# Router logits with the router weights stationary in four column groups, instead of the tokens stationary and the router weights moving

## The chip, the cores and the metric

The kernel runs on one Trainium2 chip, on all 8 of its cores, each of which works on 2048 of the 16384 tokens with no exchange between them. The metric is the device time in microseconds (us) of the slowest core, from the start of the program to its end.

## What is computed

The reference is one layer of a model with width 1024: gated linear attention with 16 heads, a residual and a layer norm, then a mixture of experts with a residual and a layer norm.

```
q, k = elu(x Wq^T / 8) + 1, elu(x Wk^T) + 1;   v = x Wv^T;   g = sigmoid(x Wg^T + bg)
S_t = g_t S_(t-1) + k_t v_t^T per head;         y_t = q_t S_t
x1 = layernorm(x + y Wo^T)
logits = x1 Wr^T + rb                           # 8 experts
cw = the two largest of sigmoid(logits), the rest 0
out = layernorm(x1 + shared(x1) + sum over e of cw_e expert_e(x1))
```

The change is about the line of the logits. Wr is 8 x 1024, and the product is made in float32, since it decides which experts a token goes to.

## The kernel before

**Stages.** A core first runs over the 2048 tokens ahead of its own, to get the state S at its start (TensorE at L511, L505, L524). Then comes the attention loop over its own 16 tiles of 128 tokens (iterations i = 0 to 15), then the shared expert's first eight tiles, the blocks of routed tokens (gathered rows of x1 and gathered expert weights, L736 and L747), and at the end the shared expert's other half with the second layer norm.

**One iteration of the attention loop on TensorE**, in its order: two halves of the k product (L505); the first half of the q product; the transposes of x1 of tile i - 2 (`x1_transpose`, L599); the second half of q; in every fourth iteration (i % 4 == 2) two float32 products of gate sums (`cumulate`, L585 and L586); the logits of tile i - 2 (`logits`, L606); the transposes of k (L659); the first half of the v product (L505); the transposes of q (L667), which wait for both halves of the gated q; the second half of v; in some iterations gates or the ranks (`ranks`, L612, L613) of the router; the scores (L690, L692); the output projection of tile i - 1 in two halves of eight matmuls (`oproj`, L624); the state product (L524); the two parts of y (L709, L719).

**The logits before.** x1 of a tile, 128 tokens x 1024, is transposed on TensorE in float32 into banks 6 and 7. ScalarE copies it out in two halves to `x1tf` (`x1t_evac`, L914), 8 pieces of 128 features x 128 tokens. For each piece the tokens are the stationary operand and the 8 columns of the router weights move; the eight products add up in 8 columns of bank 5, one row for each token:

```
for k in range(8):
    mm = te.matmul(bank(5, 0, 8), x1tf[:, k * 128:(k + 1) * 128], wrt[:, k * 8:(k + 1) * 8], ...)
mm.then_inc(s_lgmm, 1)
```

VectorE adds the bias (`add_rb`, L1144) into `lgw`, and its semaphore `s_lg` lets TensorE write bank 5 again. After four tiles ScalarE takes an exponential of `lgw` (`route_exp`, L326), VectorE makes the mask of the two largest (`route_mask`, L1164 to L1183), TensorE the ranks within the tile group (L612, L613), and VectorE reads and adds them up (`route_rank`, `route_run`).

**What else hangs on it.** Each engine works in the order of its own program, and semaphores tie the engines together. VectorE in an iteration: layer norm of x1 (`apply_ln`, L1125), feature map and gate of k (L1132, L1134), the bfloat16 copy of x1 transposed (`xbt_copy`, L1138), feature map and gate of q (L1132, L1134), in every fourth iteration the gate differences (`main_d`, L1112 and L1114), the bias add (L1144), the copy of k transposed (L1235), in every fourth iteration the route mask, the four masked copies of the scores (L1242), the residual and its statistics (`residual`, L1151, L1154, L1158), the state (L1208 to L1213). ScalarE: the state in bfloat16 (L918), the inverse deviation (L897, L899), the exponentials and relus of k (L857, L858), two copies of x1 (L906, L914), the exponentials and relus of q, the copies of v (L955) and of q transposed (L953), of y (L923). The last two tiles lie outside the loop: `x1_transpose(14)`, `logits(14)` and `oproj(15)` directly behind it, then `x1_transpose(15)` in the shared expert's second step (it == 1) and `logits(15)` in the third (it == 2). POOL issues the large loads, SP the others; neither waits for the logits or the router before the expert blocks.

Of the kernel before, what the change touches and what calls it, by code (L numbers as in the profile page):

```python
# [17 lines left out]
D = 1024  # L18
# [6 lines left out]
EPS = 1e-5  # L25
# [48 lines left out]
def build_program():  # L74
# [53 lines left out]
    lgw = sb("lgw", 32)  # L128
    rex = sb("rex", 32)
# [97 lines left out]
    def sem(name):  # L227
        return stack.enter_context(nc.semaphore(name))

    with stack:  # L230
# [37 lines left out]
            sem(n) for n in ("ln_stats", "ln_rstd", "x1", "x1b", "x1t_mm", "x1t_f", "x1t_b", "lg_mm", "lg"))  # L268
        s_re, s_mask, s_rkmm, s_rkrd = (
# [229 lines left out]
        def _(te):  # L499
# [103 lines left out]
            def logits(i):  # L603
                te.wait_ge(s_x1tf, 2 * i + 2)
                for k in range(8):
                    mm = te.matmul(bank(5, 0, 8), x1tf[:, k * 128:(k + 1) * 128], wrt[:, k * 8:(k + 1) * 8],  # L606
                                   start=(k == 0), stop=(k == 7))
                mm.then_inc(s_lgmm, 1)
# [6 lines left out]
            def oproj(i):  # L615
                te.wait_ge(s_ye, 2 * i + 2)
                for h in range(2):
                    te.wait_ge(s_wo[h], 16)
                    if h == 0 and i + 1 < NT:
                        te.wait_ge(s_qr, 2 * (i + 1) + 2)  # L620
                    elif i + 1 < NT:
                        te.wait_ge(s_vev, 2 * (i + 1) + 1)
                    for k in range(8):
                        mm = te.matmul(pbank(i + 1, 6 + h), ytb[:, k * 128:(k + 1) * 128],  # L624
                                       wo[h][:, k * 512:(k + 1) * 512], start=(k == 0), stop=(k == 7))
                    mm.then_inc(s_omm, 1)
# [4 lines left out]
            for i in range(NT):  # L631
# [39 lines left out]
                if i >= 2:  # L671
                    te.wait_ge(s_lg, i - 1)
# [28 lines left out]
                if j == 2 and g >= 1:  # L701
                    te.wait_ge(s_rkrd, g)
                state(khat[:], vtok, 5, s_smm)
# [84 lines left out]
            for it in range(16):  # L788
                if it == 0:
                    te.wait_ge(s_xbt, 8)  # L790
                gate_up(0, it, 2 * it, 512, shrhs(0), 2)
                if it == 1:
                    x1_transpose(15)
                if it == 2:
                    te.wait_ge(s_lg, 15)
                    logits(15)
                if it == 4:
                    te.wait_ge(s_lg, 16)
                    ranks(3)
# [37 lines left out]
        def _(sc):  # L837
# [70 lines left out]
            def x1t_evac(i):  # L908
                sc.wait_ge(s_x1t, i + 1)
                if i > 0:  # L910
                    sc.wait_ge(s_lgmm, i)
                    sc.wait_ge(s_xbt, i)
                for h in range(2):
                    sc.activation(x1tf[:, h * 512:(h + 1) * 512], bank(6 + h), AF.Copy).then_inc(s_x1tf, 1)  # L914
# [102 lines left out]
        def _(ve):  # L1017
# [88 lines left out]
            def main_d(g):  # L1106
                ve.wait_ge(s_cs_mm, g + 1)
                if g > 0:
                    ve.wait_ge(s_gek, g)
                    ve.wait_ge(s_lgmm, 4 * (g - 1) + 1)  # L1110
# [28 lines left out]

            def add_rb(i):  # L1140
# [5 lines left out]
            def residual(i):  # L1146
                ve.wait_ge(s_xr[i % 3], 16 * (i // 3 + 1))
                for h in range(2):
                    ve.wait_ge(s_omm, 2 * i + h + 1)
# [66 lines left out]
            for i in range(NT):  # L1216
# [15 lines left out]
                if i >= 2:  # L1232
                    add_rb(i - 2)
# [24 lines left out]
            add_rb(14)  # L1258
# [179 lines left out]
            for it in range(16):  # L1438
# [6 lines left out]
                if it == 2:  # L1445
                    add_rb(15)
# [106 lines left out]
for _n, _w in (("idf", 128), ("trif", 128), ("sufx", 128), ("onesf", 128), ("wrt", 64), ("wga", 128), ("bgb", 64),  # L1553
# [18 lines left out]
def _consts(sel, wg, bg, wr, rb):  # L1572
# [6 lines left out]
    def tiles(wt):  # L1579
# [6 lines left out]
        wrt=tiles(wr.T), wga=tiles(wg.T), bgb=row(np.tile(bg, 4)), rbb=row(rb), sel=one * sel, eps=one * EPS,  # L1586
# [51 lines left out]
```

## Time and profile before

| | |
|---|---|
| median of 3 runs | 1797.2 us (1796.62 to 1805.1) |
| the profiled execution's own time | 1804.15 us |
| its span on the slowest core (core 5) | 1802.6 us |
| spans of the 8 cores | 1748.5 to 1802.6 us |
| TensorE, matmuls / weight loads busy | 1650.2 us / 1059.0 us |
| VectorE / ScalarE / POOL busy | 666.9 us / 421.0 us / 249.3 us |
| granted TensorE clock, mean on core 5 | 0.971 |

All durations come from the one profiled execution, on core 5. PE is TensorE's matmuls, PEld its weight loads, DVE VectorE, ACT ScalarE. A float32 matmul of two passes stands as two matmuls in the trace, so the 8 matmuls of a tile's logits are 16 records. A matmul is recorded with its latency, so a row of several spans a bit more than the time until the next one starts. The granted clock is 1.00 at 2.4 GHz and 0.50 at 1.2 GHz.

### The profile page before, as it was taken

How to read it: one execution, taken by the hardware profiler on the slowest of the kernel's cores; microseconds unless marked ns; L12 is line 12 of the kernel's file. 1: busy time of each engine (PE TensorE's matmuls, PEld its weight loads, DVE VectorE, ACT ScalarE, POOL GpSimd, SP SyncE). 2: the span in 40 equal slices, each digit the busy share in tenths (PEclk: the TensorE clock that was granted, in tenths of full speed). 3: DMA queues.
4: the chain of work that ended last, by engine and by line, in shares of the span. 5: the costliest groups of instructions: out<-in, count | busy, mean ns of one | idle time of the engine just before them, and what ended most of it. 6: DMA issues, size and time to landing. Idle time of an engine off the chain costs nothing.

```text
span 1802.6 us, 34860 instructions; the slowest of 8 cores (1748.5 to 1802.6 us)
## 1 busy us (share of the span) xinstructions
PE 1650.2 (92%) x13024; PEld 1059.0 (59%) x13024; DVE 666.9 (37%) x1322; ACT 421.0 (23%) x907; POOL 249.3 (14%) x273
## 2 busy tenths in 40 slices
PE   5999998989889999899797997997979989999896
PEld 2444554545444447677675775776758767764342
DVE  2445767676734412122121211221212112214676
ACT  2233454444422101111111111111111111211100
POOL 2000000000000001212112122121121221103232
PEclk9999999989989999999899999999999989999998
DMA  9955111111196856939769399396792984999974
GB/s 157 183 84 95 60 60 59 60 57 63 48 155 118 137 123 130 186 65 184 138 110 186 75 170 186 74 189 121 120 187 64 176 179 76 184 206 235 301 233 164
DMA packets 61538, 243.33 MB, mean 135 GB/s; under 512 B 17536, under 2 KB 21760, under 8 KB 54976
## 3 DMA queue, kind: packets, MB, share of 16 engines
q0 software_dynamic: 41360, 169.67, 54.6%
q1 hardware_dynamic: 20016, 71.43, 10.9%
q8 instruction: 111, 1.82, 0.4%
q14 instruction: 51, 0.42, 0.1%
HBM read 713.41 MB, written 47.71 MB: 422 GB/s over the span
## 4 chain that ended last, share of the span: by engine, by line
PE 69%; DMA 18%; DVE 6%; issue 4%; ACT 1%; POOL 1%; DVEq 0%; SPq 0%; ACTq 0%; POOLq 0%
PE PS L736 38%; DMA ring<-WALL,idxw 13%; PE PS L747 13%; PE PS L505 10%; PE PS L624 4%; DMA xp<-XPW 2%; DMA OUT<-xf 2%; PE PS L606 1%; PE PS L599 1%; DMA x1tf<-SA 1%; PE PS L775 1%; DVE bst L1154 1%; PE PS L690 0%; DMA xf<-X1F 0%; DVE sst L1213 0%
## 5 line engine op out<-in xcount | busy, mean ns | idle before, releaser
L736 PE MATMUL PS<-xgt,ring 128*128 128x256 bf16 (+1 forms) x3776 | 367.8, 262 | 63.3 <-DMA ring<-WALL,idxw 59.7
L1265 DVE TENSOR_TENSOR hbuf<-sg,PS 128x256 bf16<-128x256 bf16 (+2 forms) x432 | 184.2, 426 | 568.9 <-PE PS L736 555.0
L736 PEld LDWEIGHTS PS<-xgt,ring 128*128 128x128 bf16 x3776 | 332.0, 101 | 96.2 <-issue 64.8
L747 PE MATMUL PS<-ring,hbuf 128*128 128x512 bf16 x1760 | 384.1, 379 | 1.8 <-DVE xf L1474 1.8
L966 ACT ACTIVATE sg<-PS 128x256 bf16<-128x256 f32 (+2 forms) x432 | 167.3, 388 | 642.7 <-PE PS L736 575.1
L747 PEld LDWEIGHTS PS<-ring,hbuf 128*128 128x128 bf16 x1760 | 171.8, 98 | 204.4 <-issue 2.2
L736 PE MATMUL PS<-xb,ring 128*128 128x512 bf16 x1024 | 223.5, 381 | 6.9 <-DVE hbuf L1265 5.8
L736 PE MATMUL PS<-xgt,spare 128*128 128x256 bf16 (+1 forms) x2112 | 203.7, 258 | 6.3 <-DMA spare<-WALL,idxw 6.3
L430 POOL DMA_INDIRECT ring<-WALL,idxw x105 | 104.2, 993 | 749.7 <-PE PS L736 389.3
L736 PEld LDWEIGHTS PS<-xgt,spare 128*128 128x128 bf16 x2112 | 182.6, 98 | 26.4 <-issue 6.7
L736 PEld LDWEIGHTS PS<-xb,ring 128*128 128x128 bf16 x1024 | 100.1, 98 | 129.0 <-issue 10.5
L1502 DVE COPY xf<-PS 128x512 f32<-128x512 f32 x39 | 27.0, 691 | 249.9 <-PE PS L747 249.9
L1012 ACT ACTIVATE xf<-PS 128x512 f32<-128x512 f32 x39 | 23.3, 597 | 264.1 <-PE PS L747 264.1
L414 POOL DMA_DIRECT2D ring<-WSH x12 | 9.3, 780 | 527.6 <-PE PS L505 483.0
L857 ACT ACTIVATE eu<-PS 128x512 bf16<-128x512 f32 x96 | 58.9, 613 | 47.1 <-PE PS L505 47.1
L624 PE MATMUL PS<-wo,v 128*128 128x512 bf16 x256 | 65.4, 414 | 0.0
L505 PE MATMUL PS<-wk,xp 128*128 128x512 bf16 x256 | 59.2, 391 | 6.6 <-DMA wk<-WK 6.5
L505 PE MATMUL PS<-wq,xb 128*128 128x512 bf16 x256 | 60.8, 382 | 0.0
L505 PE MATMUL PS<-wv,xb 128*128 128x512 bf16 x256 | 60.5, 379 | 0.0
L505 PE MATMUL PS<-wk,xb 128*128 128x512 bf16 x256 | 59.7, 387 | 0.0
L858 ACT ACTIVATE eu<-PS 128x512 bf16<-128x512 f32 x96 | 59.1, 616 | 0.0
L505 PE MATMUL PS<-wv,xp 128*128 128x512 bf16 x256 | 57.5, 379 | 0.8 <-DMA wv<-WV 0.8
(215 smaller groups left out, 1202.2 us busy)
## 6 DMA issues: line engine op xcount, KB each, us to landing
ring<-WSH POOLq DMA_DIRECT2D x12, 2048.0 KB, 29.5
YS<-xf SPq DMA_DIRECT2D x39, 512.0 KB, 18.3
xf<-XR SPq DMA_DIRECT2D x16, 512.0 KB, 3.9
X1F<-xf SPq DMA_DIRECT2D x16, 512.0 KB, 2.6
xf<-X1F SPq DMA_DIRECT2D x16, 512.0 KB, 5.8
OUT<-xf SPq DMA_DIRECT2D x16, 512.0 KB, 7.3
xp<-XPW POOLq DMA_DIRECT2D x4, 1024.0 KB, 44.3
xb<-XW POOLq DMA_DIRECT2D x4, 1024.0 KB, 89.0
```

What stands on the lines that cost most here:

```text
L430: gp.indirect_dma_start(out=pair_buf(b + 1, s)[:], out_offset=None, in_=WALL[:], in_offset=bass.IndirectOffsetOnAxis(idxw[:, col:col + 1], 0),
L505: mm = te.matmul(out, xsrc(k), slab[:, k * 512:(k + 1) * 512], start=(k == 0), stop=(k == 7))
L599: mm = te.transpose(bank(6 + k // 4, (k % 4) * 128, (k % 4 + 1) * 128), xfs(i)[:, k * 128:(k + 1) * 128], idf)
L624: mm = te.matmul(pbank(i + 1, 6 + h), ytb[:, k * 128:(k + 1) * 128], wo[h][:, k * 512:(k + 1) * 512], start=(k == 0), stop=(k == 7))
L736: mm = te.matmul(bank(2 * up + c % 2, 0, n), pair_buf(seq, q)[:, up * 4096 + k * 512 + ii * 128:up * 4096 + k * 512 + (ii + 1) * 128], rhs ...
L747: mm = te.matmul(bank(4 + 2 * (c % 2) + oh), hbuf[:, ki * hst + c * 128:ki * hst + c * 128 + 128], ring[s][:, w0:w0 + 512], start=(ki == 0 ...
L857: local(sc.activation(e, src, AF.Exp, scale=scale))
L858: sc.activation(r, src, AF.Relu, scale=scale).then_inc(sig, 1)
L966: sc.activation(sg[:, (m % 2) * 512:(m % 2) * 512 + n], bank(m % 2, 0, n), AF.Silu).then_inc(s_sg, 1)
L1012: sc.activation(xfs(u)[:, 0:512], bank(4 + 2 * (c % 2)), AF.Copy).then_inc(s_ya, 1)
L1265: ve.tensor_tensor(hout, sg[:, (m % 2) * 512:(m % 2) * 512 + n], bank(2 + m % 2, 0, n), ALU.mult).then_inc(s_h, 1)
L1502: ve.tensor_copy(xfs(u)[:, 512:1024], bank(5 + 2 * (c % 2))).then_inc(s_yv, 1)
```

## The change

For each of the 8 pieces of features the router weights are stationary, 8 columns padded with zeros to 32, and x1 transposed moves, 128 columns. Piece k goes to column group k % 4, that is to partitions 32 (k % 4) onward of bank 5, columns 256 to 383; pieces k and k + 4 add up there. VectorE copies the 128 x 128 result to `lgs` (`logits_copy`, where the bias add stood), and one more float32 product with `lgs` stationary and a constant `sum4` of 8 columns moving adds the four parts and turns the result back to one row for each token (`logits_sum`). That product stands between the two halves of the output projection; the bias add moves to between the two halves of the residual. TensorE waits for the bias add (`s_lg`) now ahead of the state product, and ahead of `logits_sum` in two of four iterations for VectorE's read of the gates or the ranks, as they share bank 5. For tile 15 the copy is in the shared expert's third step, sum and bias add in the fourth. The constants grow by 200 columns of float32.

```diff
+    lgs = sb("lgs", 128)
...
             def logits(i):
                 te.wait_ge(s_x1tf, 2 * i + 2)
                 for k in range(8):
-                    mm = te.matmul(bank(5, 0, 8), x1tf[:, k * 128:(k + 1) * 128], wrt[:, k * 8:(k + 1) * 8],
-                                   start=(k == 0), stop=(k == 7))
-                mm.then_inc(s_lgmm, 1)
+                    r = 32 * (k % 4)
+                    mm = te.matmul(bank(5, 256, 384, r, r + 32), wrt[:, k * 32:(k + 1) * 32],
+                                   x1tf[:, k * 128:(k + 1) * 128], start=(k < 4), stop=(k >= 4),
+                                   skip_group_check=True)
+                mm.then_inc(s_lgp, 1)
+
+            def logits_sum(i):
+                te.wait_ge(s_lgs, i + 1)
+                te.matmul(bank(5, 0, 8), lgs[:], cfs("sum4"), start=True, stop=True).then_inc(s_lgmm, 1)
...
             def oproj(i):
                 te.wait_ge(s_ye, 2 * i + 2)
                 for h in range(2):
+                    if h == 1 and i >= 1:
+                        if (i + 1) % 4 == 1 and (i + 1) // 4 < 3:
+                            te.wait_ge(s_gz, 4 + (i + 1) // 4 + 2)
+                        if (i + 1) % 4 == 2 and i + 1 >= 4:
+                            te.wait_ge(s_rkrd, (i + 1) // 4)
+                        logits_sum(i - 1)
...
                 if i >= 2:
-                    te.wait_ge(s_lg, i - 1)
+                    te.wait_ge(s_lgs, i - 1)
...
+                if i >= 2:
+                    te.wait_ge(s_lg, i - 1)
                 state(khat[:], vtok, 5, s_smm)
...
                 if it == 2:
                     te.wait_ge(s_lg, 15)
                     logits(15)
+                if it == 3:
+                    logits_sum(15)
...
             def x1t_evac(i):
                 sc.wait_ge(s_x1t, i + 1)
                 if i > 0:
-                    sc.wait_ge(s_lgmm, i)
+                    sc.wait_ge(s_lgp, i)
...
+            def logits_copy(i):
+                ve.wait_ge(s_lgp, i + 1)
+                if i > 0:
+                    ve.wait_ge(s_lgmm, i)
+                ve.tensor_copy(lgs[:], bank(5, 256, 384)).then_inc(s_lgs, 1)
...
             def residual(i):
                 ve.wait_ge(s_xr[i % 3], 16 * (i // 3 + 1))
                 for h in range(2):
+                    if h == 1 and i >= 1:
+                        add_rb(i - 1)
                     ve.wait_ge(s_omm, 2 * i + h + 1)
...
                 if i >= 2:
-                    add_rb(i - 2)
+                    logits_copy(i - 2)
                 ve.wait_ge(s_ktmm, i + 1)
...
             xbt_copy(14)
-            add_rb(14)
+            logits_copy(14)
             residual(15)
...
                 if it == 2:
+                    logits_copy(15)
+                if it == 3:
                     add_rb(15)
...
-("wrt", 64)
+("wrt", 256), ("sum4", 8)
...
-        wrt=tiles(wr.T),
+        wrt=tiles(np.concatenate([wr.T, np.zeros((D, 24), np.float32)], axis=1)),
+        sum4=(p[:, None] % 32 == e[None, :]),
```

## Rows read from the trace of the kernel before

**Rows 1.** Busy time by stretch (us, each engine; PEclk, DMA share, GB/s): loop

```profile
200.00:293.00 93.00, 87.85 (x833) 50.92 (x835) 67.13 (x125) 46.37 (x95) 0.00 (x0) 1.00 0.19 66
```

**Rows 2.** Timeline of iteration 8 (start, us, engine, line, operation, count)

```profile
328.32 1.06 PE L599 MATMUL PS<-cf,xf 128*128 128x128 f32 x8 [0.26 <-DVE xf L1125]
...
329.22 1.89 PE L505 MATMUL PS<-wq,xb 128*128 128x512 bf16 x8
...
329.96 1.11 ACT L914 ACTIVATE x1tf<-PS 128x512 f32<-128x512 f32 x2
...
331.21 1.92 PE L606 MATMUL PS<-cf,x1tf 128*128 128x8 f32 x16
...
332.99 0.61 PE L659 MATMUL PS<-cbt,khat 128*128 128x128 bf16 x8
...
333.44 1.89 PE L505 MATMUL PS<-wv,xb 128*128 128x512 bf16 x8
...
334.35 0.69 DVE L1134 TENSOR_TENSOR qhat<-qhat,geq 128x512 bf16<-128x512 bf16 x1
...
335.19 0.61 PE L667 MATMUL PS<-cbt,qhat 128*128 128x128 bf16 x8
...
341.76 0.69 DVE L1151 TENSOR_TENSOR xf<-xf,PS 128x512 f32<-128x512 f32 x1 [0.70 <-PE PS L624]
```

**Rows 3.** Waits from 200 to 506 us (total, times, longest)

```profile
PE PS L612 <- DVE msk L1183: 8.9, 3, 3.2
...
PEld PS L667 <- issue: 4.0, 13, 0.3
```

**Rows 4.** Timeline of TensorE at the end of iteration 6

```profile
296.70 1.89 PE L624 MATMUL PS<-wo,v 128*128 128x512 bf16 x8
298.52 0.44 PE L524 MATMUL PS<-v,khat 128*64 128x64 bf16 x16
...
299.46 0.64 PE L719 MATMUL PS<-w,v 128*64 128x128 bf16 x16
```

**Rows 5.** Timeline of iteration 11, gated q and its transposes

```profile
405.44 0.69 DVE L1134 TENSOR_TENSOR qhat<-qhat,geq 128x512 bf16<-128x512 bf16 x1
...
406.88 0.61 PE L667 MATMUL PS<-cbt,qhat 128*128 128x128 bf16 x8
```

**Rows 6.** Timeline of the gate sums in iteration 6

```profile
283.05 0.33 PE L585 MATMUL PS<-gl,cf 128*128 128x64 f32 x2
...
283.21 0.39 PE L586 MATMUL PS<-gl,cf 128*128 128x64 f32 x2
```

**Rows 7.** Busy time by stretch, iteration 6 and behind the loop

```profile
292.70:296.10 3.40, 3.26 (x40) 1.68 (x39) 2.48 (x5) 0.00 (x0) 0.00 (x0) 0.50 0.01 2
...
511.10:514.50 3.40, 3.40 (x12) 1.92 (x13) 0.17 (x1) 0.00 (x0) 0.00 (x0) 0.50 1.06 234
```

**Rows 8.** Groups of VectorE instructions that read PSUM, whole run

```profile
L1502 DVE COPY xf<-PS 128x512 f32<-128x512 f32 x39 | 27.0, 691 | 249.9 <-PE PS L747 249.9
...
L1144 DVE TENSOR_TENSOR lgw<-PS,cf 128x8 f32<-128x8 f32 x16 | 2.6, 161 | 3.9 <-PE PS L606 3.9
...
L1112 DVE COPY gae<-PS 128x64 f32<-128x64 f32 x4 | 0.9, 219 | 1.3 <-PE PS L586 1.3
```

**Rows 9.** Timeline behind the loop, logits and output projection

```profile
508.75 3.56 PE L606 MATMUL PS<-cf,x1tf 128*128 128x8 f32 x16 [1.44 <-ACT x1tf L914]
...
512.16 6.46 PE L624 MATMUL PS<-wo,v 128*128 128x512 bf16 x16
```

**Rows 10.** Timeline in the shared expert, ScalarE's table, mask, ranks

```profile
547.45 1.28 ACT L326 ACT_TABLE_LOAD   x1
...
554.88 0.19 DVE L1183 TENSOR_TENSOR msk<-oh,oh 128x32 bf16<-128x32 f32 x1
...
556.88 0.18 PE L612 MATMUL PS<-msk,cbt 128*128 128x32 bf16 x1
```

**Rows 11.** Issues of transfers, the constants (KB, us to landing)

```profile
cf<-CF SPq DMA_DIRECT2D x1, 496.5 KB, 4.0
```

More of the change, by code:

```diff
@@ L268, in build_program @@
             sem(n) for n in ("ln_stats", "ln_rstd", "x1", "x1b", "x1t_mm", "x1t_f", "x1t_b", "lg_mm", "lg"))
+        s_lgp, s_lgs = sem("lg_part"), sem("lg_part_copy")
         s_re, s_mask, s_rkmm, s_rkrd = (
@@ L1109, in main_d @@
                     ve.wait_ge(s_gek, g)
-                    ve.wait_ge(s_lgmm, 4 * (g - 1) + 1)
+                    ve.wait_ge(s_lgp, 4 * (g - 1) + 1)
                 ae = gae[:, 64 * g:64 * g + 64]
@@ L1552 @@
 CF_N = 0
-for _n, _w in (("idf", 128), ("trif", 128), ("sufx", 128), ("onesf", 128), ("wrt", 64), ("wga", 128), ("bgb", 64),
+for _n, _w in (("idf", 128), ("trif", 128), ("sufx", 128), ("onesf", 128), ("wrt", 256), ("sum4", 8), ("wga", 128), ("bgb", 64),
                ("rbb", 8), ("sel", 1), ("eps", 1), ("mhalf", 1), ("pref", 32), ("tok", 1), ("io", 128), ("qsz", T // BIG), ("e7", 8),
@@ L1585, in _consts @@
         idf=np.eye(128), trif=(p[:, None] <= p[None, :]), sufx=(p[:, None] > p[None, :]), onesf=np.ones((128, 128)),
-        wrt=tiles(wr.T), wga=tiles(wg.T), bgb=row(np.tile(bg, 4)), rbb=row(rb), sel=one * sel, eps=one * EPS,
+        wrt=tiles(np.concatenate([wr.T, np.zeros((D, 24), np.float32)], axis=1)),
+        sum4=(p[:, None] % 32 == e[None, :]), wga=tiles(wg.T), bgb=row(np.tile(bg, 4)), rbb=row(rb), sel=one * sel, eps=one * EPS,
         mhalf=one * -0.5, pref=row(np.tile(8 - e, 4)), tok=p[:, None], io=row(p), qsz=row([BIG * (a + 1) for a in range(T // BIG)]),
```

## The prediction

> **What bounds the kernel now.** I read the busy time by stretch first. Over the stretch from 200 to 293 us, inside the attention loop, TensorE is busy 87.85 of 93 us, at the full clock; VectorE 67, ScalarE 46 [rows 1]. The change touches the attention loop (iterations 0 to 15) and the start of the shared expert, so what counts is whether TensorE's time in the loop is really what the loop waits for. The timeline of one plain iteration, number 8, tells that [rows 2]. ScalarE ends the copy of x1 transposed at 331.07 (329.96 plus 1.11); the logits begin at 331.21, 0.14 us after. The V product follows at 333.44, and its eight matmuls, 0.216 us each (512 columns at 2.4 GHz are 0.213), are through at 335.17. VectorE ends the gated q at 335.04 (334.35 plus 0.69), and TensorE's transposes of it start at 335.19, 0.15 us behind. So TensorE arrives there within 0.02 us of the moment at which the semaphore lets it go. Both engines are level: TensorE through logits and V, and ScalarE and VectorE through copy, feature map and gate. The wait view says the same of the whole loop: the weight loads of these transposes sat idle in 13 of the 14 iterations with logits, 4.0 us in all [rows 3]. From the transposes of q on, TensorE leads again: V, scores, output projection; VectorE waits 0.70 us for the second half of the projection at 341.76, before the residual, the statistics, the state and then the layer norm of the next iteration.
>
> **The logits on TensorE.** Removed: 16 weight loads of 128 float32 columns and 16 passes of 8 moving columns per tile. From 331.21 to the next product at 332.99 it is 1.78 us, 0.11 us a pass [rows 2]. Added: 16 passes of 128 moving float32 columns behind 32-column weights. No row has such a pass in a column group. The nearest is the transpose of x1, one float32 pass of 128 moving columns: eight between 328.32 and the Q product at 329.22, 0.11 us each [rows 2]. Without any overlap, 16 x 0.11 = 1.76 us; with four groups fully side by side, a quarter, 0.44. What the trace shows of column groups: the last product of an iteration, 16 bfloat16 matmuls of 128 moving columns that alternate between two groups, spans 0.64 us [rows 4], where only eight full-width transposes of q, also of 128 columns, span 0.61 [rows 2]. So neighbours in different groups overlap. In the new product a float32 matmul issues its two passes one behind the other into the same group, and only the second of one can lie beside the first of the next. That makes about 9 passes in a row of 16, 0.99 us, which I take. Changing between full and column-tiled arrays costs too: the last eight full-width matmuls start at 296.70 and should be through at 298.43, and the column-tiled state product starts at 298.52 [rows 4], 0.09 us; twice, 0.18. The logits then take 1.17 us, with 0.62 and 1.94 as ends, against 1.78.
>
> The page TensorEngine Tiling (Array Packing) of the Trainium skill says in its Key Properties that changing the tiling mode drains TensorE. By that rule the new logits pay for it twice a tile, 16 times in all; the trace agrees, with 0.09 us each time.
>
> **What the saved 0.6 us is worth in the loop: nothing.** TensorE waits for q at the same point, and q comes from the transposed x1 through ScalarE and VectorE, none of which the change shortens. Only where TensorE is late there does it gain. That is iteration 11, where q is ready at 406.13 (405.44 plus 0.69) and TensorE arrives at 406.88 [rows 5]: 0.75 less the usual 0.15, so -0.6 us. The idle time at the transposes of q grows by 0.6 us in the other iterations.
>
> **The sum product.** One float32 product with 128 stationary and 8 moving columns now stands in the middle of the output projection, which is on the path: VectorE waits for the projection's second half, and everything up to the next layer norm hangs on that [rows 2]. In the gate sums, a float32 product of two passes took 0.16 us to the next one (283.05 to 283.21) [rows 6]; two passes at 0.11 are 0.22. I take 0.17, near the measured product, and both as ends. Fourteen iterations (2 to 15): +2.4 us, ends 2.2 and 3.1. Its own wait, for VectorE's copy, costs nothing: that copy follows q directly at 335.04, and the projection lies behind another V product and the scores. Behind that wait the second half of the projection is queued, and behind it the state product. In iterations 6, 10 and 14 it also waits for the rank counts to be read; they are read after four copies of masked scores, some 4 x 0.69 = 2.8 us, against 8 x 0.216 = 1.7 us for the first projection half at the full clock, but 3.4 at half of it. In iteration 6 the clock is 0.50 there [rows 7], so I put 0, and 1.0 in all as the end.
>
> **VectorE.** The copy of 128 x 128 stands where the bias add (161 ns) stood. Between the 64-column copy (219 ns) and the 512-column one (691 ns) it comes to 0.29 us [rows 8]: +0.13 us before the copy of k transposed. In plain iterations TensorE is on the V product for 1.7 us then, which covers it; with the cover gone it would be 14 x 0.13. In iterations 6, 10 and 14 the route mask follows, for which TensorE waits 8.9 us in three times [rows 3]; there it counts, +0.4 us. The add itself moves into the residual, where VectorE has those 0.70 us idle.
>
> **Ends.** Behind the loop nothing covers TensorE: logits of tile 14 from 508.75, output projection at 512.16, 3.41 us at the half clock [rows 9], and the clock is still 0.50 after that [rows 7]. At that clock my 1.17 becomes about 2.1, and the sum product 0.33: -1.0 us. If the clock rises at the same moment as before it is -0.4; if it comes back early enough for the second half of the projection to run at the full clock, -2.1. In the shared expert, tile 15 gains 0.6 and pays 0.17. But the add now comes after the fourth block and ScalarE's exponential behind it, with a table load of 1.28 us that before ran ahead of need; the mask, ready at 555.07 for a product at 556.88 [rows 10], comes some 2.0 us later (that load, the add's 0.16, the exponential and two hand-overs of 0.15) against 1.8 of slack, so 0.2 of the gain is lost. I put -0.2, ends -0.5 and +0.2. The constants grow by 200 columns, 102 KB on 496.5 KB that took 4.0 us [rows 11], at a start at which TensorE waits for loads: at most +0.8, which I take, at least 0.
>
> **Sum.** 0.8 + 2.4 + 0.4 - 0.6 - 1.0 - 0.2 = +1.8 us. Ends: -0.6 (0 + 2.2 + 0.4 - 0.6 - 2.1 - 0.5) and +5.1 (0.8 + 3.1 + 0.4 + 0 - 0.4 + 0.2, plus 1.0 for the rank wait). Against the profiled execution's own 1804.15 us that is 1806.0. That execution stands 7 us above the median of the runs, 1797.2, and so I forecast 1799.0 for the median.
>
> **Rivals.** First, TensorE bounds the loop after all, and the saving counts in all 16 tiles. For it speaks its 94% of busy time. Against it stands the fixed 0.15 us behind q. Per tile 1.78 - 1.17 - 0.17 = 0.44, 7 us in all: 1790. With full overlap, 1.78 - 0.62 - 0.17 = 0.99, 16 us: 1781. Chance 0.09. Beside this: the section Performance Considerations of the same page of the Trainium skill recommends just this swap with column tiling for a narrow moving operand, as a gain of up to four times. By that rule the page would have the 1781; the trace here has no float32 product in a group.
>
> Second, slower: the clock. TensorE's new idle time stands before the transposes of q, 0.6 us in each of 11 plain iterations, up to 1.2 with full overlap. If the granted clock falls there as it does behind the loop, a stretch at half clock of some 3.4 us [rows 7] loses up to 1.7 us of TensorE's work; it decides from about 5 iterations on. All 11: +19 us, 1818. Against it: in the stretch of rows 1 the clock is 1.00 with waits in most iterations. Chance 0.06.
>
> Third, a float32 pass in a column group costs double, 0.22 us, with no overlap: 16 x 0.22 + 0.18 = 3.7 us per tile, 1.9 over the old one, and q waits for TensorE instead: 14 x 1.9 = 27, with the ends about 1831. Chance 0.04. Fourth, the change does not do what it says and the groups run one after the other at the old price: 1.94 us, 0.15 over the slack of each iteration, 2 us in all, and 2 more at the ends: 1803. Chance 0.05.
>
> **How the numbers follow.** The forecast has 0.76. Its own range, with the ends above and a scatter of the median like that between the runs shown, is 1793 to 1804. The range of 1790 to 1805 adds the weak first rival and the fourth, and leaves out the strong first, second and third. Faster or slower by over 0.5% (9 us), about what a measurement of this kernel can tell from no change: faster 0.07, from the strong first rival and scatter; slower 0.10, from the second and third; within it 0.83.
>
> **What would show it.** After the change: logits of 1.0 to 1.3 us from first pass to the transposes of k; TensorE's idle time before the transposes of q up from 0.02 to about 0.6 us, these still 0.15 us behind VectorE's q; the period of a plain iteration up by 0.17; the two projection halves apart by two short passes; the copy 0.29 us. Wrong would be a shorter period, q arriving earlier, or a clock below 1.00 in plain iterations.

## The result and the profile after

| | before | after |
|---|---|---|
| median of 14 runs each, same chip | 1794.58 us (1784.77 to 1805.1) | 1780.88 us (1776.64 to 1998.53) |
| ratio | | 0.9935, interval 0.9909 to 0.996 |
| the profiled execution's own time | 1804.15 us | 1780.7 us |
| its slowest core | 1802.6 us (core 5) | 1779.2 us (core 4) |

The changed kernel is faster by 0.65%, some 12 us, and below the low end of the predicted range. Executions such as the one at 1998.53 us, in which the cores of a whole die showed a lower granted clock, enter neither the ratios nor the mean spans below.

First the loop, where nothing is gained. The timeline of iteration 8 of the changed kernel, the rows that answer to [rows 2]:

```profile
328.74 1.06 PE L601 MATMUL PS<-cf,xf 128*128 128x128 f32 x8 [0.27 <-DVE xf L1143]
...
329.64 1.89 PE L507 MATMUL PS<-wq,xb 128*128 128x512 bf16 x8
...
330.37 1.11 ACT L932 ACTIVATE x1tf<-PS 128x512 f32<-128x512 f32 x2
...
331.63 0.65 PE L609 MATMUL PS<-x1tf,cf 128*32 128x128 f32 x16
...
332.21 0.62 PE L673 MATMUL PS<-cbt,khat 128*128 128x128 bf16 x8
...
332.66 1.89 PE L507 MATMUL PS<-wv,xb 128*128 128x512 bf16 x8
...
334.76 0.69 DVE L1152 TENSOR_TENSOR qhat<-qhat,geq 128x512 bf16<-128x512 bf16 x1
...
335.37 0.28 DVE L1162 COPY lgs<-PS 128x128 f32<-128x128 f32 x1
...
335.57 0.68 DVE L1261 COPY w<-PS 128x1024 bf16<-128x1024 bf16 x1
335.60 0.61 PE L681 MATMUL PS<-cbt,qhat 128*128 128x128 bf16 x8 [1.04 <-DVE qhat L1152]
...
340.17 0.28 PE L616 MATMUL PS<-cf,lgs 128*128 128x8 f32 x2
...
340.31 1.89 PE L638 MATMUL PS<-wo,v 128*128 128x512 bf16 x8
...
341.38 0.16 DVE L1168 TENSOR_TENSOR lgw<-PS,cf 128x8 f32<-128x8 f32 x1
...
342.30 0.69 DVE L1177 TENSOR_TENSOR xf<-xf,PS 128x512 f32<-128x512 f32 x1 [0.77 <-PE PS L638]
```

The logits take 0.58 us (331.63 to the next product at 332.21) where they took 1.78. All of the 1.20 us is given back at the transposes of q (L681): they now wait 1.04 us, and they start 0.15 us behind the gated q (334.76 plus 0.69), as they did before the change. The waits over the whole loop, in total, times and longest, the answer to [rows 3]:

```profile
PEld PS L681 <- issue: 19.8, 14, 1.5
...
PE PS L681 <- DVE qhat L1152: 13.3, 14, 1.0
```

The weight loads of these transposes sat idle for 4.0 us in 13 iterations before, and for 19.8 us in 14 now. That is where 15.8 us of saved TensorE time went. Iteration 11 was the exception before, [rows 5], with TensorE 0.75 us behind q; now it is 0.15 us behind there too, as in every iteration on every core:

```profile
406.13 0.69 DVE L1152 TENSOR_TENSOR qhat<-qhat,geq 128x512 bf16<-128x512 bf16 x1
...
406.97 0.61 PE L681 MATMUL PS<-cbt,qhat 128*128 128x128 bf16 x8 [0.23 <-DVE qhat L1152]
```

The sum product costs what stands between the halves of the projection (340.17 to 340.31, 0.14 us), and the period of a plain iteration, from one x1 transpose to the next, is 20.51 us against 20.38. So the loop is a little slower. From its first x1 transpose to the transposes of q of iteration 15 it takes 299.51 us in the mean of the cores, and took 298.05.

Next the place where something is gained. TensorE behind the loop, the answer to [rows 9]:

```profile
507.14 1.06 PE L601 MATMUL PS<-cf,xf 128*128 128x128 f32 x8 [2.78 <-DVE xf L1143]
509.64 1.08 PE L609 MATMUL PS<-x1tf,cf 128*32 128x128 f32 x16 [1.44 <-ACT x1tf L932]
510.65 3.59 PE L638 MATMUL PS<-wo,v 128*128 128x512 bf16 x8
514.04 0.43 PE L616 MATMUL PS<-cf,lgs 128*128 128x8 f32 x2
514.33 2.34 PE L638 MATMUL PS<-wo,v 128*128 128x512 bf16 x8
517.82 1.46 PE L752 MATMUL PS<-xb,ring 128*128 128x512 bf16 x6 [1.15 <-DVE xf L1177]
```

The logits take 1.01 us (to 510.65) at the half clock, not 3.41. From their start to the first product of the shared expert it is 8.18 us, where before it was 11.02 (508.75 to 519.77). The last projection half runs at the full clock for most of its length, which it didn't before: the stretch at half clock ends sooner. By windows (columns as in [rows 7]):

```profile
508.50:515.30 6.80, 5.66 (x29) 2.72 (x30) 1.75 (x4) 0.99 (x2) 0.00 (x0) 0.50 1.04 197
```

and in the kernel before, beside the row of [rows 7] from 511.10 to 514.50:

```profile
507.70:511.10 3.40, 2.35 (x12) 2.38 (x12) 0.69 (x1) 0.91 (x2) 0.00 (x0) 0.50 0.99 142
...
514.50:517.90 3.40, 3.40 (x9) 1.21 (x8) 0.69 (x1) 0.00 (x0) 0.00 (x0) 0.50 0.98 181
```

So the changed kernel has 6.8 us at clock 0.50 here; it is so on five of the eight cores, 3.4 us on the other three, and it was 10.2 us on all eight before. Taken on every core from the transposes of q of iteration 15 to the first product of the shared expert, this part went from 24.26 us to 21.0 us in the mean, 3.3 us less.

In the shared expert the mask of the last tiles and its product, the answer to [rows 10]:

```profile
547.94 0.16 DVE L1168 TENSOR_TENSOR lgw<-PS,cf 128x8 f32<-128x8 f32 x1
548.18 1.28 ACT L328 ACT_TABLE_LOAD   x1 [3.72 <-DVE lgw L1168]
...
553.78 0.19 DVE L1209 TENSOR_TENSOR msk<-oh,oh 128x32 bf16<-128x32 f32 x1
...
554.12 0.18 PE L620 MATMUL PS<-msk,cbt 128*128 128x32 bf16 x1
```

ScalarE's table load now waits for the add, and the product starts 0.15 us behind the mask (553.97), so it waits for it. The stage still became shorter, 170.84 to 170.11 us.

The startup shows nothing: the loop's first k product starts at 155.9 us in the mean of the cores, before it was 156.6.

### The profile page after: what moved, and what is told of

Read it like the earlier page. It is cut to its first block, busy times and chain, and to the rows that moved or that the text cites. A ratio compares the mean times of both kernels' runs of the same rounds, so it can differ in the third digit from the quotient of the medians.

```text
span 1779.2 us, 35006 instructions; the slowest of 8 cores (1733.4 to 1779.2 us)
## 1 busy us (share of the span) xinstructions
PE 1632.0 (92%) x13056; PEld 1038.3 (58%) x13056; DVE 669.6 (38%) x1338; ACT 422.1 (24%) x907; POOL 247.3 (14%) x273
## 4 chain that ended last, share of the span: by engine, by line
PE 64%; DMA 19%; DVE 9%; issue 5%; ACT 2%; POOL 1%; DVEq 0%; SPq 0%; ACTq 0%; POOLq 0%
PE PS L752 38%; PE PS L763 13%; DMA ring<-WALL,idxw 13%; PE PS L507 7%; PE PS L638 4%; DMA OUT<-xf 3%; DMA xp<-XPW 2%; DVE qhat L1150 1%; DVE khat L1150 1%; ACT eu L876 1%; DVE bst L1180 1%; DVE khat L1152 1%; DVE qhat L1152 1%; PE PS L791 1%; DVE sst L1239 1%
```

## The experiments

Each is given with its ratio to the kernel before in the same set of runs. A ratio goes by the slowest core, and its interval, 5 to 9 us to either side, is as wide as the effects here. So a second figure stands beside it: the mean span of the eight cores, averaged over the same runs, as the difference to the kernel before, with its standard error. For the kernel before this span was 1764.8, 1764.3, 1772.7 and 1770.3 us in the four sets (`e1` to `e4`; `e5` to `e9`; `e10` to `e12`; `e13` and `e14`). The record gives the first and the third set the same chip number, so these 8 us are more than a difference of chips, and only kernels of one set are compared. The letters of the theories are those of each expectation.

### Is it the layout of memory?

The constants grow by 200 columns and a buffer is added, so everything behind them moves. `e1_layout` is the kernel before with the new layout alone:

```diff
-("wrt", 64),
+("wrt", 64), ("padx", 200),
+    lgs = sb("lgs", 128)
```

> The kernel before, with nothing changed but its memory: 200 unused float32 columns in the constants and 128 unused columns behind lgw, so that every later buffer lies where the changed kernel has it. Question: the changed kernel is 0.65% faster, some 3 us of it before the expert blocks and some 13 us (mean of the cores) in them, where the change computes nothing. Theory A (addresses of the buffers or of the constants decide how fast gathered weights land): 0.993 to 0.996, and the gathers of the weights land in 20 us as after, against 22. Theory B (the earlier or different start of the expert blocks does it): 0.999 to 1.002, gathers at 22 us.

Measured: 0.9999 (0.9972 to 1.0027), mean span -0.1 us ±1.3. `e2_old_layout` is the changed kernel with the addresses of before; the padded router weights and `sum4` are made on VectorE at the start and lie behind everything else:

```diff
-("wrt", 256), ("sum4", 8),
+("wrt", 64),
+    wr32 = sb("wr32", 256)
+    sum4 = sb("sum4", 8)
```

> The changed kernel with the memory of before: constants of the old size, all old buffers at their old places; the padded router weights, the summing matrix and the copy lie in free memory at the end, and VectorE builds the first two ahead of the first weight loads. Theory A (addresses): only what the loop and its end give, 3 us, 0.998; gathers at 22 us. Theory B (start of the expert blocks): 0.993 to 0.995 as the changed kernel, gathers at 20 us. In the loop both expect the period of 20.51 us, logits of 0.58 us and 1.0 us of idle time ahead of the transposes of q.

Measured: 0.9952 (0.9922 to 0.9983), mean span -6.1 us ±1.6. `e3_sbuf_shift` is the kernel before with the buffers moved and the constants' transfer as it was:

```diff
     cf = sb("cf", CF_N)
+    padx = sb("padx", 192)
```

> The kernel before, with unused columns in SBUF only, so that every later buffer lies 1280 bytes higher, as after, and the constants in DRAM keep their size. If theory A holds by the place in SBUF: 0.993 to 0.996. If it holds by the place in DRAM, or not at all: 0.999 to 1.002.

Measured: 0.9982 (0.995 to 1.0015), mean span -0.2 us ±1.9. The gain stays with the products and leaves with them; neither addresses nor the larger constants make it or cost anything that can be seen. The second sign that the expectations name, how fast gathered weights land, tells nothing: the median was 22.4 us before and 20.3 after on the slowest cores, but in the changed kernel alone it runs from 13.9 to 20.3 us over the cores with records, and the slowest cores of `e1_layout` and `e2_old_layout` have none.

### Are the loop's parts read rightly?

`e4_sum_in_gap` puts the sum product into the new idle time ahead of the transposes of q and the copy ahead of the gate of q:

```diff
                     else:
+                        if i >= 2:
+                            logits_sum(i - 2)
                         te.wait_ge(s_qhat, 2 * i + 2)
...
                 if i >= 2:
                     xbt_copy(i - 2)
+                    logits_copy(i - 2)
```

> The changed kernel with the sum product moved out of the output projection into TensorE's idle time ahead of the transposes of q, the 128 x 128 copy moved ahead of the gates of q, where VectorE waits 0.29 us for ScalarE, and the bias add back at its old place. My theory of the loop (q bounds it, and all that stands on TensorE behind q counts): the period of a plain iteration falls from 20.51 back to 20.38 us, the loop is some 2 us shorter than in the changed kernel, so 0.991 to 0.994 to the kernel before. A theory by which TensorE's own work bounds the loop expects no change in the period, as the same products run.

Measured: 0.9964 (0.992 to 1.0008), mean span -11.1 us ±1.7. The period of a plain iteration came to 20.48 us, not the 20.38 of before: the sum product has left the path, but the copy stands ahead of the gates of q, and q comes some 0.1 us later. The path through q is that close. The ratio misses the 0.991 to 0.994 that was expected, while the mean span fell by more than in any other kernel of the set, and by more than these stretches explain (table below).

`e5_one_group` keeps the swap and gives up the column groups: all eight pieces go to group 0, one behind the other, and `sum4` takes the rows of that group alone.

```diff
-                    r = 32 * (k % 4)
-                    mm = te.matmul(bank(5, 256, 384, r, r + 32), ...
+                    mm = te.matmul(bank(5, 256, 384, 0, 32), ...
```

> The changed kernel with all eight pieces in column group 0, one behind the other, and a summing matrix that takes the rows of that group alone. The logits of a tile should go from 0.58 us to some 1.9 us (16 passes at 0.107 and the changes of array mode), which shows what the four groups give side by side. My theory of the loop says that the saved 1.3 us are worth nothing in it: with 1.9 us TensorE comes some 0.15 us late to the transposes of q, so the period goes from 20.51 to 20.6 to 20.7 us and the loop is 1 to 2 us longer, plus 2 to 3 us behind it, where nothing covers the logits: ratio to the kernel before 1.000 to 1.003. If TensorE's own work bounded the loop, the period would grow by 1.3 us and the kernel would be at 1.010.

Measured: 0.9991 (0.9954 to 1.0029), mean span +0.7 us ±1.2. This run is the fourth rival come true. In its timeline, an iteration of the loop and the stretch behind it:

```profile
334.44 1.91 PE L608 MATMUL PS<-x1tf,cf 128*32 128x128 f32 x16
336.28 0.62 PE L671 MATMUL PS<-cbt,khat 128*128 128x128 bf16 x8
...
512.34 3.60 PE L608 MATMUL PS<-x1tf,cf 128*32 128x128 f32 x16 [1.44 <-ACT x1tf L930]
515.87 2.81 PE L636 MATMUL PS<-wo,v 128*128 128x512 bf16 x8
```

The logits last 1.84 us, the period is 20.58, and behind the loop they last 3.53 us, about as before. So a pass of 128 columns in a group of 32 costs the same 0.11 us as the old one, and what makes the new product short is the overlap of the groups alone.

Behind the loop this kernel is 2.1 us slower than the changed one, as was put, yet still 1.2 us faster than the kernel before, though its logits are no shorter. The first projection half behind them (L636) is partly at the full clock and the second wholly: the clock was 0.50 for 6.8 us on six of the eight cores and for 10.2 us on two, where it was 10.2 us on all eight before. So the sooner return of the clock comes with the swapped product even where that is as long as the old one; which of its features does it was not tried.

`e9_loop_only` has the new logits in tiles 0 to 13 and the old ones in 14 and 15, `e8_end_only` the reverse:

```diff
 # e9_loop_only, in logits
+                if i >= 14:
+                    for k in range(8):
+                        mm = te.matmul(bank(5, 0, 8), x1tf[:, k * 128:(k + 1) * 128], wrt[:, k * 32:k * 32 + 8], ...
+                    mm.then_inc(s_lgmm, 1)
+                    return
 # e8_end_only, in the logits of before
+                if i >= 14:
+                    for k in range(8):
+                        r = 32 * (k % 4)
+                        mm = te.matmul(bank(5, 256, 384, r, r + 32), wrt[:, k * 32:(k + 1) * 32], ...
```

> The complement: the new logits for tiles 0 to 13 in the loop, the old ones for 14 and 15. My reading: the period is 20.51 us, the loop 1 to 2 us longer, nothing gained behind it, so 0 to +2 us, ratio 0.999 to 1.002. The rival, that the gain comes from a lighter loop: 0.994 to 0.997.

> The new logits for tiles 14 and 15 alone, which lie behind the loop; tiles 0 to 13 have the old ones. By my reading of the two profiles the new form costs 0.13 us in each loop iteration (the sum product inside the output projection) and gives some 3 to 4 us behind the loop, half of it by the clock that rises sooner. So this kernel should be at least as fast as the changed one: 4 to 5 us less than before ahead of the expert blocks, ratio 0.994 to 0.998. A rival, that the gain comes from a lighter loop: 0.999 to 1.001.

Measured: `e9_loop_only` 1.0000 (0.9969 to 1.003), mean span +1.6 us ±1.7, period 20.52; `e8_end_only` 0.9958 (0.993 to 0.9985), mean span -8.1 us ±1.2, period 20.39. Fourteen of the sixteen tiles bring nothing and cost about 14 x 0.13 = 1.8 us, worked out from the period. The two tiles at the end carry the whole gain. Behind its loop the second kernel shows the rows of the changed one:

```profile
506.23 1.08 PE L610 MATMUL PS<-x1tf,cf 128*32 128x128 f32 x16 [1.44 <-ACT x1tf L932]
507.24 3.59 PE L640 MATMUL PS<-wo,v 128*128 128x512 bf16 x8
510.63 0.43 PE L622 MATMUL PS<-cf,lgs 128*128 128x8 f32 x2
510.91 2.39 PE L640 MATMUL PS<-wo,v 128*128 128x512 bf16 x8
```

### How much is the clock behind the loop?

What made the old logits so dear there was the half clock. Ahead of it TensorE idles 2.78 us for the layer norm of x1, transposes for 1.06 us and idles 1.44 us for ScalarE's copy, and the clock falls in between. `e11_projection_first` leaves the logits of before as they are and moves the last output projection, which needs neither, into that idle time:

```diff
+            te.wait_ge(s_oe, 30)
+            oproj(15)
             te.wait_ge(s_s, NT)
             x1_transpose(14)
             logits(14)
-            oproj(15)
...
+            residual(15)
             xbt_copy(14)
             add_rb(14)
-            residual(15)
```

> The kernel before with its old logits everywhere; only the order behind the loop differs: the last output projection comes ahead of the transposes and the logits of tile 14, so that it fills TensorE's waits of 2.8 and 1.4 us, and VectorE's last residual comes ahead of the copy of tile 14. If what the change gains is the stretch behind the loop (waits, and a clock at half until the projection is nearly done), this gains there too, without column groups: the first product of the shared expert 4 to 7 us earlier, ratio 0.994 to 0.997. If column groups as such are needed, 0.999 to 1.001.

`e12_both` has this order and the new logits of tiles 14 and 15, with the sum product of tile 14 behind the first step of the shared expert.

> The same order behind the loop with the new logits for tiles 14 and 15, the sum product of tile 14 behind the first step of the shared expert. Both gains share a cause, the half clock behind the loop, so they should not add up: 0.5 to 1.5 us less than the projection-first kernel with old logits (1.78 less 0.6 at the full clock), ratio 0.992 to 0.996.

Measured: `e11_projection_first` 0.9985 (0.9949 to 1.0022), mean span -5.4 us ±1.9; `e12_both` 0.9942 (0.9903 to 0.9981), mean span -14.9 us ±2.2. The first ratio misses the 0.994 to 0.997 that was expected and can't be told from 1; the case for the order rests on the stretch and the mean span. TensorE behind the loop, the first kernel:

```profile
503.67 3.40 PE L624 MATMUL PS<-wo,v 128*128 128x512 bf16 x15 [1.44 <-ACT v L924]
506.91 1.04 PE L599 MATMUL PS<-cf,xf 128*128 128x128 f32 x8
509.38 1.92 PE L606 MATMUL PS<-cf,x1tf 128*128 128x8 f32 x16 [1.44 <-ACT x1tf L915]
511.16 1.02 PE L736 MATMUL PS<-xb,ring 128*128 128x512 bf16 x4
```

and the second:

```profile
505.89 3.61 PE L638 MATMUL PS<-wo,v 128*128 128x512 bf16 x16 [1.23 <-ACT v L942]
509.34 1.04 PE L601 MATMUL PS<-cf,xf 128*128 128x128 f32 x8
511.81 0.64 PE L610 MATMUL PS<-x1tf,cf 128*32 128x128 f32 x16 [1.44 <-ACT x1tf L933]
512.39 7.08 PE L750 MATMUL PS<-xb,ring 128*128 128x512 bf16 x32
```

The same old logits now take 1.78 us (509.38 to 511.16), for the clock is 1.00 through the whole stretch, here in the window of the first kernel (columns as in [rows 7]), and so it is from 502 to 517 us in the second:

```profile
500.00:515.00 15.00, 12.07 (x108) 7.38 (x109) 7.97 (x15) 6.10 (x12) 0.74 (x1) 1.00 1.03 171
```

From the transposes of q of iteration 15 to the shared expert, 24.26 us become 17.0 by the order alone and 15.7 with the new logits on top (in the first kernel one core of eight has 6.8 us at half clock, which begin just ahead of its shared expert). So of the 3.41 us that the old logits took here, 1.63 was the clock. And the new product, where the clock is full, is worth 17.0 - 15.7 = 1.3 in this stretch, close to the 1.20 us that it saves in itself. The mean spans of the two kernels lie much further apart, by 9.5 us ±1.8, and no stretch ahead of the expert blocks shows why.

### Does a microsecond ahead of the expert blocks count for more?

The stretches above add up to less than the mean spans lost (table below). The blocks with their gathered weights could multiply what happens ahead of them. `e6_extra_work` adds to the kernel before 28 products that nothing reads, inside the shared expert, and `e10_end_and_extra` adds the same to `e8_end_only`:

```diff
+                if it == 9:
+                    for k in range(28):
+                        te.matmul(bank(4), ring[2][:, (k % 8) * 512:(k % 8) * 512 + 128], shrhs(0)(k % 8, 0), ...
```

> The kernel before with 28 more products of 512 columns in the shared expert, whose result nobody reads: 28 x 0.216 = 6.0 us of TensorE's time ahead of the expert blocks, on all cores alike. It tells what a shift of the start of the expert blocks is worth at the end. Theory B1 (a shift is handed on one to one, and what the changed kernel gains beyond its 3 us is scatter of the blocks): mean of the cores up by 6 us, ratio 1.003 to 1.004. Theory B2 (the blocks amplify a shift of their start, as the changed kernel's 3 us became 6 in the mean of the cores): up by 12 us, 1.007.

> The kernel with the new logits for tiles 14 and 15 alone, plus the 28 unread products (6.1 us) in the shared expert. The mean of the cores fell by 8 us with the new end, of which the profile shows 5 to 6 us ahead of the expert blocks; 6.1 us put in front of them cost 3.8 us. If the whole gain is the earlier start of the blocks, this kernel is back at the kernel before: mean of the cores -2 to +1 us, ratio 0.999 to 1.001. If the new end gives something besides the start (2 to 4 us), it stays at -4 us, 0.997 to 0.998.

Measured: `e6_extra_work` 1.0037 (1.0008 to 1.0065), the shared expert 6.0 us longer, mean span +3.8 us ±1.1; `e10_end_and_extra` 0.9983 (0.9943 to 1.0022), mean span -0.8 us ±2.1. Six microseconds ahead of the blocks cost at most six; there is no multiplier, and the blocks rather take up a part. The -0.8 us of `e10_end_and_extra` lies where it was put if the whole gain of the new end is the earlier start of the blocks (-2 to +1), and its error doesn't exclude the -4 us of the other reading. Its ratio can't be told from 1.

The last two runs split the end once more: `e13_tile14_only` and `e14_tile15_only` have the new logits in one tile each.

```diff
 # e13_tile14_only
-                if i >= 14:
+                if i == 14:
 # e14_tile15_only
-                if i >= 14:
+                if i == 15:
```

> The kernel before with the new logits for tile 14 alone (tile 15 keeps the old product). Account by the stretches (theory A): from the q transposes of iteration 15 to the first shared product 21.45 us instead of 24.26, the shared expert unchanged at 170.84, so the mean span of the eight cores 2.8 us shorter and the ratio 0.998 to 0.999. Theory B, the 3 to 7 us that the account leaves open in the kernels with new logits at the end come from the lower clock loss ahead of the shared expert: the mean span 6 to 8 us shorter, as with both tiles, ratio 0.996. Theory C, they come with tile 15: the mean span 2.8 us shorter here too, and the next run carries the rest.

> The kernel before with the new logits for tile 15 alone, inside the shared expert (tile 14 keeps the old product). Theory A: the stretch before the shared expert unchanged at 24.26 us with 10.2 us at half clock, the shared expert 170.11 instead of 170.84, so the mean span 0.7 us shorter, ratio 0.9996. Theory B: the same as A. Theory C, the open part comes with tile 15: the mean span 4 to 6 us shorter, ratio 0.997.

Measured: `e13_tile14_only` 0.999 (0.9942 to 1.0037), mean span -5.0 us ±2.6, behind the loop 21.5 us and the shared expert 170.84; `e14_tile15_only` 0.9971 (0.9929 to 1.0014), mean span -4.7 us ±2.5, behind the loop 24.27 and the shared expert 170.13. Both stretches answer as every theory had it. The ratios can't be told from 1, and the spans don't choose between the tiles or the theories.

### The account

The left column is worked out from each kernel's own trace, ahead of the expert blocks alone: 14 times the change of the plain period, the stretch behind the loop against 24.26, the shared expert against 170.84. The right one is measured.

| kernel | loop + behind it + shared, us | mean span against before, us |
|---|---|---|
| e1_layout | 0 | -0.1 ±1.3 |
| e3_sbuf_shift | -0.2 | -0.2 ±1.9 |
| e9_loop_only | +1.8 - 0.2 = +1.6 | +1.6 ±1.7 |
| e5_one_group | +2.8 - 1.2 + 0.6 = +2.2 | +0.7 ±1.2 |
| e6_extra_work | +6.0 | +3.8 ±1.1 |
| e11_projection_first | -7.2 + 0.3 = -6.9 | -5.4 ±1.9 |
| the changed kernel | +1.8 - 3.3 - 0.7 = -2.2 | -5.6, across sets |
| e2_old_layout | +1.8 - 2.8 - 0.7 = -1.7 | -6.1 ±1.6 |
| e4_sum_in_gap | +1.4 - 3.0 - 0.7 = -2.3 | -11.1 ±1.7 |
| e8_end_only | -2.8 - 0.7 = -3.5 | -8.1 ±1.2 |
| e10_end_and_extra | -2.8 + 5.3 = +2.5 | -0.8 ±2.1 |
| e12_both | -8.6 - 0.5 = -9.1 | -14.9 ±2.2 |
| e13_tile14_only | -2.8 | -5.0 ±2.6 |
| e14_tile15_only | -0.7 | -4.7 ±2.5 |

(For the kernel before, the spans of all cores are not on record in the runs of the main comparison. The changed kernel's 1758.9 us stands here against the kernel before in the first two sets. As that one moved by 8 us between sets, this row is weak; `e2_old_layout`, the same products with the old addresses, is the row to go by.)

The first six rows, without the column groups at the end, agree with the account within about twice their errors. The last eight, all with the new product in tile 14, tile 15 or both, lie below it, by 2.2 to 8.8 us, 4.6 in the mean. Kernels of one set say the same without the kernel before: `e12_both` lies 9.5 us ±1.8 below `e11_projection_first`, where the account has 2.2, and `e8_end_only` 9.7 ±1.9 below `e9_loop_only`, where it has 5.1.

By this account these microseconds fall behind the shared expert, and there the traces scatter as much. From the first product of the expert blocks to the first of the shared expert's other half it is 879 to 898 us in the mean of the cores from one profiled execution to the next, and a core's time there is about 848 us (837 to 860) plus what TensorE idles in it (some 20 to 70 us, most of it for gathered weights). The mean over the profiled executions is 887.0 us for the eight kernels of the last rows and 890.6 for the other six and the kernel before, 3.6 ±2.3 us apart: it points the same way and proves nothing. No row ties this idle time to the logits. This part of the gain, in the changed kernel more than half of it, stays open.

## Why the prediction was wrong

**What bounds the loop: right.** Both engines were read as level, with q coming from ScalarE and VectorE. The idle time went to the transposes of q, they start 0.15 us behind q in every iteration, iteration 11 (late on six of the eight cores before) included, and the loop alone gives 1.0000. The first rival, with TensorE as the bound of all 16 tiles, falls: it would have been 16 us, from the loop. That the measured median lies where it put it is chance.

**The size of the logits: wrong, by the overlap.** The step was: "a float32 matmul issues its two passes one behind the other into the same group, and only the second of one can lie beside the first of the next", about 9 passes in a row, 1.17 us. Measured: 0.58, below the low end of 0.62. The start times of the 16 passes in iteration 8 of the changed kernel, in ns after the first:

```
first four      0    7   13   20
next four     108  140  147  153
next four     217  249  256  262
last four     325  358  365  372
transposes of k from 577
```

Four passes run together and the next four follow 0.11 us behind: four rows of 0.108 us, not nine. The rest is the change of mode: from the last pass to the first transpose it is 0.205 us instead of 0.108, so 0.10 us, where 0.09 was put. Two passes in the same group stand 0.11 us apart, as `e5_one_group` shows, so four that start within 20 to 47 ns must be passes of four different groups: the two passes of a matmul don't keep the next matmul waiting, which the step had taken for granted. The section Performance Considerations of the page TensorEngine Tiling (Array Packing) of the Trainium skill names this swap with fourfold column tiling for a moving operand of 32 columns. The trace agrees with the four for the passes, four in the time of one; for the whole of it, with sum product and mode changes, it is 1.78 against 0.58 + 0.14.

**The sum product and VectorE: right where it can be seen.** 0.14 us for 0.17, the copy 0.28 us for 0.29, the period +0.13 for +0.17. Fourteen of them make +1.8 us instead of +2.4. The 0.4 us for the route masks and the -0.6 for iteration 11 can't be told apart: the whole loop grew by 1.5 us (298.05 to 299.51) for the 2.2 that these two and the sum product add up to, and profiled executions with the old loop differ among themselves by 2 us (297.4 to 299.5, and 301.0 once).

**Startup: 0.8 put, nothing measured.** `e1_layout` has the transfer of 102 KB more and costs nothing that can be seen (-0.1 us ±1.3), and the changed kernel's loop did not start later; I had taken the upper end of a bound.

**Behind the loop: the sign right, the size not.** This is the term of the sum that failed by most. -1.0 us was put, with ends of -0.4 and -2.1; it is -3.3. The logits' share was 3.41 - 2.1 = 1.3, it is 3.41 - 1.01 = 2.4: the missed overlap, doubled by the half clock. The sum product takes back 0.3 (514.04 to 514.33), as put. The other 1.2 in the mean of the cores is the clock, which comes back sooner; I had it as an end, "early enough for the second half of the projection to run at the full clock", with a price worked from the longer logits. `e5_one_group` has this part of the gain without the shorter product. `e8_end_only` and `e9_loop_only` show that the end, with tile 15, is where the gain comes from.

**The shared expert: -0.2 put, -0.7 measured,** again the overlap: 1.20 saved, 0.14 for the sum product, and 0.3 lost on the mask, which is now what its product waits for, as was put.

With these the same sum is +1.8 - 0.6 in iteration 11 at most, - 3.3 - 0.7: about -2.5 us, a forecast of no change. The runs have the changed kernel faster by 12 us (7 to 16) on its slowest core, and `e2_old_layout` by 6.1 ±1.6 in the mean of its cores. So even the mended sum would have fallen short, by 3 us or more: the prediction had no term for what follows behind the shared expert, and what shortens it isn't settled. The range was too narrow for another reason too. The slowest of eight cores is set in those blocks, in which TensorE's idle time differs by tens of microseconds from core to core, and the range took its scatter from three runs.

**The second and third rivals** fall: the clock stayed at 1.00 on all cores in the iterations with no mask in or just ahead of them (2 to 5, 8, 9, 12 and 13), with the 1.04 us idle, and a pass in a group costs 0.11, not 0.22. The fourth is what `e5_one_group` builds: in itself no gain, as expected.

## What to carry to other kernels

Ask of a shorter product what its successor waits for: here 1.2 us saved in each of 14 iterations were worth nothing, and the same saving counted only in the two tiles at the end, where the next stage stands behind TensorE's own work. Work that stood alone behind a pause was the dearest here, since it ran at half clock. Look there first, and fill the pause with work that is ready: moving one projection took 7.2 us from that stretch, where the new product took 3. The passes of eight small float32 products, spread over four column groups, took a quarter of the time that they took in one group (0.58 us against 1.84 with the change of mode). And compare kernels only with runs of the same set: the same kernel moved by 8 us from one set to another, as much as the effects sought.

## What the runs showed of the hardware

- Float32 passes in four column groups overlap fully, 16 passes in the time of four (0.108 us each at full clock). One group alone keeps the old price, 1.84 us.
- The clock behind the loop depends on what TensorE does in and behind the pause: 10.2 us at half on 46 of 48 cores with the old logits, 6.8 on 45 of 48 with the new and 3.4 on three, 6.8 on six of eight with the new in one group though these are as long as the old, and none on 15 of 16 with the projection ahead of them.
- Cores 0 and 1, 2 and 3, and so on are tied together in some way. Spans of the cores in the profiled execution of the changed kernel:

```profile
core 0: 1753.4 us, clock 0.988
core 1: 1775.9 us, clock 0.979
core 2: 1772.7 us, clock 0.977
core 3: 1748.1 us, clock 0.987
core 4: 1779.2 us, clock 0.976
core 5: 1751.3 us, clock 0.983
core 6: 1733.4 us, clock 0.985
core 7: 1765.3 us, clock 0.977
```

In every pair one core ends 22 to 32 us behind the other, though both came to the expert blocks within 3.4 us of each other, each by its own start. In all 233 executions that count for the ratios, of every kernel, the two cores of a pair end at least 11.6 us apart, while any two cores of different pairs now and then end within 1 us. Here the later one is the one that came to the expert blocks later, even where that was by 0.6 us only (cores 4 and 5: 690.5 and 689.9 us), and the kernel before has it in all four pairs too; over all 15 profiled executions it holds in 53 of 60 pairs. What the two share was not tried.
